# Keys and receptance in one bank, all state reads on GpSimd, a shorter warm-up and new orders

## The chip, the cores and the metric

The kernel runs on one core of a Trainium2 chip. Its engines are named as in the profile: PE (TensorE, matmul), PEld (its weight loads), DVE (VectorE), ACT (ScalarE), POOL (GpSimd) and SP (SyncE, which issues the DMAs). The metric is the device time of one execution in microseconds (us), as the median of several runs.

## The reference

A "macaron" block over x of 1024 tokens by 256 channels: half a gated feed-forward, an attention of the RWKV-6 kind, and half a feed-forward again with the same weights. Cut to what matters:

```python
x = x + 0.5 * ffn(layernorm(x))
x = x + attn(layernorm(x))
x = x + 0.5 * ffn(layernorm(x))

def ffn(x):                       # weights are integers 0..31, minus 128, by a scale per row; HID = 704
    return qlinear(silu(qlinear(x, gate)) * qlinear(x, up), down)

def attn(x):                      # 32 heads, 4 keys and 8 values each
    delta = shift_by_one_token(x) - x
    z = tanh((x + delta * mu_x) @ Wx1)                  # 5 mixes of rank 32
    mr, mw, mk, mv, mg = z @ Wx2                        # per mix
    r, k, v, g = (x + delta * m) @ W                    # for m, W of each
    w = tanh((x + delta * mw) @ Ww1) @ Ww2 + bw
    decay = exp(-exp(w))
    # per head and token: kv = k (x) v;  o = r . (S + bonus * kv);  S = S * decay + kv
    on = (o - mean(o)) * rsqrt(var(o) + eps) * gn_w + gn_b
    return (on * silu(g)) @ Wo
```

## The kernel before, in words

The 1024 tokens are cut into four quarters of 256 (index h, or u and v from 0 to 7 in the feed-forwards: 0 to 3 the first, 4 to 7 the second). All activations lie with channels on partitions. Each engine runs one list of steps written out by hand as calls (`gate_up(0, 0); ...`); a step waits on semaphores for what it needs and the engines meet nowhere else. The order within each list is therefore the schedule: a step that waits holds back all behind it on its engine.

**Feed-forward of quarter u.** Columns of weights go in six chunks j (the last half as wide). `gate_up(u, j)` on PE (line 362) multiplies the normalised input, split in two parts xhi and xlo, by gate and up weights: eight matmuls of 256 columns. ACT makes `gate` (silu, line 916), DVE `hidden` (line 657), ACT `high_h` (line 926), and POOL `low_h` (line 1068; DVE `low_last` for j = 5). `down(u, j)` on PE (lines 384 and 394) adds into one bank, four matmuls. DVE `scale_down(u)` reads it, POOL `add_ffn(u)` (line 1075) adds it to x. Buffers silu and hf have a ring of three.

**Norms.** `norm_stats(l)` on DVE, `root(l)` on POOL (a power, lines 1056 to 1059), `normalise(l)` on ACT (line 895), `transpose_x(l)` on PE (line 338), then copies by ACT and DVE (`high_x` and `split_x`, or `attn_x`). The first quarter does this in two halves (`half_...`), so that work can start when half of the data has landed.

**Attention of quarter h.** DVE `shift(h)` makes delta and xmu; PE `low_rank(h)` (lines 405 and 408), ACT `low_rank_tanh`, PE `mix_rates(h)` (line 415) and `gate_rate(h)` (439); DVE `scale_delta(h, m)` (736, 731) and POOL `add_x(h, m)` (1081) make the input of each of the five mixes in a ring of four buffers. PE `project_w` (453), `decay_logit` (482) and `project(h, m)` (466) for v, k, r and g; ACT copies them out (`values`, `keys`, `receptance`, `gates`) and makes the decay (`decays`). PE `value_rep(h)` (476) spreads v in four banks, DVE `key_value(h, q)` (752) multiplies by k, DVE `scans(h, q)` (775) run the recurrence, two scans for each of four pairs q. `read_state(h, q)` multiplies the state by r: on DVE (782) for four of the sixteen pairs, on POOL (1095) for twelve. PE `key_sums(h)` (498) sums over keys. `bonus_in` (POOL, 1089), `bonus_sum` (PE, 489), `bonus_out` and `add_bonus` (DVE) add the bonus term. PE `head_mean` and `head_var` (503), DVE `centre`, `head_scale`, `gate_o`, ACT `squares`, `head_std`, `norm_affine`, PE `output` (522), and DVE `add_attn` finish the quarter.

**Banks.** Group 0 is five banks taken in turn by all steps on PE but four kinds; bank 5 is for down, 6 for the first transposes and the decay, 7 for the other transposes, `key_sums` and `output`. A step that takes a bank waits until its last reader is through.

**ACT's tables.** silu and tanh are in one set, exp and ln in another; each change is a load (line 859).

**The front.** SP issues x, the weights and tables in one queue. The gate and up weights come in three parts (`WGU_PARTS`), converted from integers by ACT (0 and 2, line 871) and DVE (1, line 592). PE multiplies zeros in the meantime (`warm_up`, line 315: three matmuls of 512 columns and one of 256, each two instructions in the trace).

Of the kernel before, what the change touches and what calls it, by code (L numbers as in the profile page):

```python
# [49 lines left out]
WARM_UP = 3  # L50
# [24 lines left out]
def macaron(nc, x, wgu, wd, table, sdown, wx1, wx2, wr, wk, wv, wg, ww1, ww2, wo, ident, rep, selector, out):  # L75
# [3 lines left out]
    with ctx:  # L79
# [66 lines left out]
        kt = sb("kt", [P, 2, TQ])  # L146
        rt = sb("rt", [P, 2, TQ])
# [142 lines left out]
        def _(pe):  # L290
# [31 lines left out]
            def half_transpose(s):  # L322
                pe.wait_ge(xn_ready if s else half_xn, 1)
                b = take_next(6, ("half_xT", s))
# [902 lines left out]
```

## Time and profile before

| | |
|---|---|
| median of 3 runs | 152.53 us (151.97 to 152.59) |
| the profiled execution | 151.92 us |
| its span, first to last instruction | 150.0 us |
| mean granted TensorE clock | 0.996 |
| busy: PE, PEld, DVE, ACT, POOL | 95%, 79%, 82%, 67%, 61% |
| moved by DMA | 6.33 MB, nearly all in the first 19 us |

An engine is busy while one of its instructions runs; matmuls overlap and their ends are modelled, so PE's busy time says how much it is fed, and the starts of its matmuls say at what pace. The time is 1.9 us more than the span.

### The profile page before, as it was taken

How to read it: one execution, taken by the hardware profiler on the slowest of the kernel's cores; microseconds unless marked ns; L12 is line 12 of the kernel's file. 1: busy time of each engine (PE TensorE's matmuls, PEld its weight loads, DVE VectorE, ACT ScalarE, POOL GpSimd, SP SyncE). 2: the span in 40 equal slices, each digit the busy share in tenths (PEclk: the TensorE clock that was granted, in tenths of full speed). 3: DMA queues.
4: the chain of work that ended last, by engine and by line, in shares of the span. 5: the costliest groups of instructions: out<-in, count | busy, mean ns of one | idle time of the engine just before them, and what ended most of it. 6: DMA issues, size and time to landing. Idle time of an engine off the chain costs nothing.

```text
span 150.0 us, 3091 instructions
## 1 busy us (share of the span) xinstructions
PE 142.6 (95%) x1012; PEld 118.5 (79%) x1012; DVE 123.6 (82%) x274; ACT 100.9 (67%) x211; POOL 91.6 (61%) x115
## 2 busy tenths in 40 slices
PE   6979999999999999999999999999999989999990
PEld 3459999988897688586867858995789779999980
DVE  2258975888899899999999999999999875684673
ACT  3379898767469731673498646794969499966750
POOL 2305868757876967559786049678284725388640
PEclk9999999999999999999999999999999999999998
DMA  4999910000000000000000000000000000001322
GB/s 115 263 346 300 296 42 2 2 0 4 2 0 0 4 0 0 0 4 0 2 0 0 4 0 0 2 0 4 0 0 0 2 4 0 0 0 32 115 70 70
DMA packets 6751, 6.33 MB, mean 42 GB/s; under 512 B 912, under 2 KB 6224, under 8 KB 6736
## 3 DMA queue, kind: packets, MB, share of 16 engines
q1 hardware_dynamic: 6736, 6.14, 14.3%
q8 instruction: 8, 0.13, 0.3%
q14 instruction: 7, 0.06, 0.1%
HBM read 5.09 MB, written 1.05 MB: 41 GB/s over the span
## 4 chain that ended last, share of the span: by engine, by line
PE 63%; DVE 19%; ACT 7%; issue 6%; POOL 3%; DVEq 0%; ACTq 0%; POOLq 0%
PE bank L362 17%; PE bank L466 11%; PE bank L394 10%; DVE state L775 7%; PE bank L315 4%; PE bank L415 3%; PE bank L405 3%; PE bank L522 2%; PE bank L338 2%; ACT xn L895 2%; PE bank L503 2%; DVE hf L657 2%; POOL hlo L1068 1%; PE bank L384 1%; PE bank L408 1%
## 5 line engine op out<-in xcount | busy, mean ns | idle before, releaser
L1068 POOL TENSOR_TENSOR hlo<-hf,hhi 128x256 fp32r<-128x256 f32 x38 | 29.1, 775 | 20.4 <-ACT hhi L926 20.0
L362 PE MATMUL bank<-xhi,wgu_r 128*128 128x256 f32 x176 | 36.6, 289 | 0.3
L362 PE MATMUL bank<-xlo,wgu_r 128*128 128x256 f32 x176 | 35.4, 282 | 0.0
L362 PEld LDWEIGHTS bank<-xhi,wgu_r 128*128 128x128 f32 x176 | 27.2, 188 | 2.3 <-issue 1.5
L657 DVE SCALAR_TENSOR_TENSOR hf<-bank,tab,silu 128x256 f32<-128x256 f32 (+1 forms) x48 | 22.3, 481 | 7.2 <-ACT silu L916 4.6
L362 PEld LDWEIGHTS bank<-xlo,wgu_r 128*128 128x128 f32 x176 | 27.0, 188 | 0.1
L916 ACT ACTIVATE silu<-bank,tab 128x256 f32<-128x256 f32 (+1 forms) x48 | 21.5, 469 | 6.3 <-PE bank L362 4.4
L1081 POOL TENSOR_TENSOR mix<-mix,xlt 128x512 f32<-128x512 f32 x20 | 22.1, 1127 | 4.3 <-DVE mix L736 2.3
L926 ACT ACTIVATE hhi<-hf 128x256 fp32r<-128x256 f32 (+1 forms) x48 | 19.4, 414 | 6.3 <-DVE hf L657 5.2
L775 DVE TENSOR_TENSOR_SCAN state<-bank,state,vrep 128x256 f32<-128x256 f32 x32 | 21.5, 730 | 0.0
L1095 POOL TENSOR_TENSOR vrep<-rt,state 128x512 f32<-128x512 f32 x12 | 15.7, 1309 | 5.1 <-DVE state L775 4.9
L1056 POOL TENSOR_TENSOR rstd<-var_eps,minus_half 128x2 f32<-128x2 f32 x11 | 8.2, 742 | 16.8 <-DVE var_eps L620 16.6
L394 PE MATMUL bank<-wd_r,hhi 128*128 128x256 f32 x80 | 17.7, 303 | 0.0
L394 PE MATMUL bank<-wd_r,hlo 128*128 128x256 f32 x80 | 16.1, 283 | 0.0
L859 ACT ACT_TABLE_LOAD x12 | 15.4, 1283 | 0.2
L895 ACT ACTIVATE xn<-xs,norm_bias,rstd 128x256 f32<-128x256 f32 x22 | 12.0, 595 | 4.6 <-POOL norm_bias L1059 4.6
L394 PEld LDWEIGHTS bank<-wd_r,hhi 128*128 128x128 f32 x80 | 12.7, 189 | 1.2 <-issue 0.7
L394 PEld LDWEIGHTS bank<-wd_r,hlo 128*128 128x128 f32 x80 | 12.3, 188 | 0.1
L736 DVE TENSOR_TENSOR mix<-bank,delta 128x512 f32<-128x512 f32 x16 | 10.3, 682 | 0.9 <-PE bank L415 0.6
L752 DVE TENSOR_TENSOR vrep<-kt,bank 128x512 f32<-128x512 f32 x16 | 10.1, 680 | 0.6 <-PE bank L476 0.6
L1075 POOL TENSOR_TENSOR xs<-xs,ffn_out 128x512 f32<-128x512 f32 x7 | 9.3, 1342 | 2.1 <-DVE ffn_out L701 2.1
L503 PE MATMUL bank<-wgu_int,rept 128*128 128x256 f32 x32 | 8.5, 388 | 0.1
(104 smaller groups left out, 254.7 us busy)
## 6 DMA issues: line engine op xcount, KB each, us to landing
xs<-x SPq DMA_DIRECT2D x3, 256.0 KB, 6.3
out<-xs SPq DMA_DIRECT2D x3, 256.0 KB, 2.1
wgu_int<-wgu SPq DMA_DIRECT2D x1, 640.0 KB, 6.3
wgu_int<-wgu SPq DMA_DIRECT2D x1, 512.0 KB, 4.9
wd_int<-wd SPq DMA_DIRECT2D x1, 384.0 KB, 7.9
xs<-x SPq DMA_DIRECT2D x2, 128.0 KB, 2.1
wgu_int<-wgu SPq DMA_DIRECT2D x1, 256.0 KB, 3.0
wd_int<-wd SPq DMA_DIRECT2D x1, 256.0 KB, 6.5
```

Source lines behind the costliest of these rows:

```text
L362: ins = pe.matmul(to, wgu_r[:, c, w:w + P], part[:, at:at + 2, c, :] if wide else part[:, at, c, :], start=(n == 0 and c == 0), stop=(n == ...
L394: ins = pe.matmul(to, part[:, j, s * P:(s + 1) * P], wd_r[:, j, :], start=(j == 0 and a == 0 and s % SUB == 0), stop=False, skip_group_che ...
L466: ins = pe.matmul(b[0:rows, o * TQ:(o + 1) * TQ], w[:, c, o * P:o * P + rows], mix[:, n % MRING, c, :], start=(c == 0), stop=(c == KC - 1))
L657: dve.scalar_tensor_tensor(hf[rows, n % RING, 0:w], b[rows, at:at + w], col(C_SU + j, rows), silu[rows, n % RING, 0:w], ALU.mult, ALU.mult ...
L775: dve.tensor_tensor_scan(state[:, h % 2, p, 1:TQ + 1], decay, vrep[:, h % 2, q, a, :], state[:, h % 2, p, 0:1], ALU.mult, ALU.add).then_in ...
L859: act.preload_act_table_set(name)
L895: ins = act.activation(xn[:, l % 2, s, :], xs[:, SUB * (l % NQ) + s, :], ACT.Identity, scale=rstd[:, l, s:s + 1], bias=norm_bias[:, l, s:s ...
L916: act.activation(silu[to:to + rows, n % RING, 0:w], b[0:rows, 0:w], ACT.Silu, scale=col(C_SG + j, slice(0, rows))).then_inc(silu_ready, 1)
L926: act.activation(hhi[rows, j, 0:w], hf[rows, n % RING, 0:w], ACT.Copy).then_inc(hhi_ready, 1)
L1068: pool.tensor_tensor(hlo[:, j, 0:w], hf[:, n % RING, 0:w], hhi[:, j, 0:w].bitcast(fp32), ALU.subtract).then_inc(hlo_ready, 1)
L1081: pool.tensor_tensor(mix[:, n % MRING, :, :], mix[:, n % MRING, :, :], xlt[:, :, TQ * h + 1:TQ * (h + 1) + 1], ALU.add).then_inc(mix_ready, 1)
L1095: pool.tensor_tensor(vrep[:, h % 2, q, :, :], rt[:, h % 2, :].unsqueeze(1).to_broadcast([P, 2, TQ]), state[:, h % 2, 2 * q:2 * q + 2, 0:TQ ...
```

## The change

- The warm-up has two matmuls of 512 columns in place of three, and the filler behind the second half transpose goes. That transpose goes to bank 7, so the two halves no longer share a bank.
- The weights come in four parts (the third part is cut in two), the third issued ahead of x(1), and ACT converts parts 0, 2 and 3.
- project(h, "k") and project(h, "r") fill the two halves of one bank. Only r signals; ACT copies both halves at once into one tile `krt` and then makes rb from the second half. So k is there when r is.
- All sixteen `read_state` are on POOL.
- ACT loads the silu table first of all.
- The lists of PE, DVE, ACT and POOL are in another order.

```diff
-WARM_UP = 3
+WARM_UP = 2
...
-WGU_PARTS = ((0, 256), (256, 768), (768, WGU))
+WGU_PARTS = ((0, 256), (256, 768), (768, 1024), (1024, WGU))
...
-        kt = sb("kt", [P, 2, TQ])
-        rt = sb("rt", [P, 2, TQ])
+        krt = sb("krt", [P, 2, 2, TQ])
+        kt, rt = krt[:, :, 0, :], krt[:, :, 1, :]
...
             def half_transpose(s):
-                b = take_next(6, ("half_xT", s))
+                b = take_next(6 + s, ("half_xT", s))
...
-                keep_busy(1, TQ)
+                if s == 0:
+                    keep_busy(1, TQ)
...
             def project(h, m):
-                b = take_next(0, (m, h))
-                for o, rows in enumerate(outs):
+                b = bank[fills["k", h][0]] if m == "r" else take_next(0, (m, h))
+                for o, rows in enumerate(outs, int(m == "r")):
...
-                done(ins, (m, h))
+                if m != "k":
+                    done(ins, ("k" if m == "r" else m, h))
...
             def key_sums(h):
-                for reader in (1, 0):
-                    pe.wait_ge(read_ready[reader],
-                               sum(((a, q) in POOL_READS) == reader for a in range(h + 1) for q in range(PAIRS)))
+                pe.wait_ge(read_ready, PAIRS * (h + 1))
...
             def keys(h):
                 b = full(act, ("k", h))
                 if h >= 2:
                     act.wait_ge(rbk_ready, h - 1)
-                    act.wait_ge(scan_ready, HV * (h - 1))
-                act.activation(kt[:, h % 2, :], b[:, 0:TQ], ACT.Copy).then_inc(k_ready, 1)
-
-            def receptance(h):
...
                     act.wait_ge(key_summed, PAIRS * (h - 1))
-                act.activation(rt[:, h % 2, :], b[:, 0:TQ], ACT.Copy).then_inc(r_ready, 1)
-                act.activation(rb[:, h % 2, :], b[:, 0:TQ], ACT.Identity, scale=col(C_BONUS)).then_inc(rb_ready, 1)
+                act.activation(krt[:, h % 2, :, :], halves(b[:, :]), ACT.Copy).then_inc(k_ready, 1)
+                act.activation(rb[:, h % 2, :], b[:, TQ:2 * TQ], ACT.Identity, scale=col(C_BONUS)).then_inc(rb_ready, 1)
...
             load(tab[:, :], table, tab_in)
+            load_wgu(2)
             load_x(1)
-            load_wgu(2)
+            load_wgu(3)
```

The new lists where the prediction speaks of them (lines kept whole, others left out):

```python
# PE
gate_up(1, 1); gate_up(1, 2); gate_up(1, 3); gate_up(1, 4); down(0, 2); transpose_x(2); down(0, 3)
down(0, 4); down(0, 5); gate_up(1, 5); gate_up(2, 0); gate_up(2, 1); transpose_x(3); gate_up(2, 2)
gate_up(2, 3); gate_up(2, 4); down(1, 0); down(1, 1); down(1, 2); down(1, 3); transpose_x(4); down(1, 4)
...
project_w(0); gate_rate(0); gate_up(3, 5); transpose_x(5); project(0, "v"); project(0, "k")
project(0, "r"); down(3, 0); value_rep(0); down(3, 1); decay_logit(0); down(3, 2); low_rank(1)
down(3, 3); down(3, 4); mix_rates(1); project(0, "g"); transpose_x(6); project_w(1); bonus_sum(0)
project(1, "v"); down(3, 5); project(1, "k"); project(1, "r"); decay_logit(1); gate_rate(1)
value_rep(1); low_rank(2); key_sums(0); mix_rates(2); project(1, "g"); gate_rate(2); bonus_sum(1)
project_w(2); head_mean(0); project(2, "v"); project(2, "k"); project(2, "r"); value_rep(2); head_var(0)
transpose_x(7); decay_logit(2); project(2, "g"); key_sums(1); low_rank(3); head_mean(1); mix_rates(3)
output(0); project_w(3); head_var(1); project(3, "v"); gate_rate(3); project(3, "k"); transpose_x(8)
project(3, "r"); value_rep(3); decay_logit(3); gate_up(4, 0); gate_up(4, 1); gate_up(4, 2); output(1)
...
key_sums(3); gate_up(5, 1); head_mean(3); output(2); down(4, 3); down(4, 4); down(4, 5); head_var(3)
...
down(6, 0); down(6, 1); down(6, 2); down(6, 3); gate_up(7, 2); down(6, 4); down(6, 5); gate_up(7, 3)
gate_up(7, 4); gate_up(7, 5); down(7, 0); down(7, 1); down(7, 2); down(7, 3); down(7, 4); down(7, 5)
# DVE
half_stats(0); half_stats(1); half_split(0); pads(); carry(0); half_split(1); middle_weights()
norm_stats(1); hidden(0, 0); hidden(0, 1); down_weights(0); norm_stats(2); split_x(1); hidden(0, 2)
...
hidden(3, 5); norm_stats(6); low_last(3); key_value(0, 0); key_value(0, 1); key_value(0, 2)
...
key_value(2, 0); key_value(2, 1); key_value(2, 2); key_value(2, 3); head_scale(0); carry(2); shift(3)
# ACT
load_silu(); half_normalise(0); weights(0); half_normalise(1); half_high_x(0); half_high_x(1)
weights(2); gate(0, 0); gate(0, 1); weights(3); high_h(0, 0); normalise(1); high_h(0, 1); gate(0, 2)
...
gates(3); high_h(4, 1); high_h(4, 2); high_x(5); squares(2); head_std(2); high_h(4, 3); gate(4, 4)
norm_affine(2); gate(4, 5); gate(5, 0); gate(5, 1); high_h(4, 4); high_h(4, 5); squares(3); high_h(5, 0)
# POOL
read_state(0, 0); add_x(1, "w"); add_x(1, "v"); add_x(1, "k"); add_x(1, "r"); read_state(0, 1)
bonus_in(1); read_state(0, 2); read_state(0, 3); add_ffn(3); add_x(1, "g"); root(7); add_x(2, "w")
add_x(2, "v"); add_x(2, "k"); read_state(1, 0); add_x(2, "r"); read_state(1, 1); read_state(1, 2)
add_x(2, "g"); read_state(1, 3); read_state(2, 0); add_x(3, "w"); add_x(3, "v"); add_x(3, "k"); root(8)
add_x(3, "r"); bonus_in(2); add_x(3, "g"); bonus_in(3); read_state(2, 1); read_state(2, 2)
...
low_h(6, 3); low_h(6, 4); add_ffn(5); low_h(7, 0); low_h(7, 1); add_ffn(6); low_h(7, 2)
```

## Rows read from the trace of the kernel before

**Rows 1.** Busy time of each engine from 45 to 118 us (instructions in brackets), granted clock.

```profile
45.00:118.00 73.00, 72.56 (x491) 56.14 (x492) 71.00 (x144) 47.23 (x93) 48.17 (x50) 1.00 0.00 1
```

**Rows 2.** Chain that ended last: start us, length us, engine and line, instructions merged.

```profile
56.10 4.33 PE bank L466 x20
...
64.06 0.56 PE bank L408 x8
64.62 0.64 PE bank L439 x8
...
67.05 1.08 PE bank L415 x16
68.13 0.99 PE bank L498 x8
...
78.92 1.07 PE bank L476 x8
...
123.54 4.28 PE bank L362 x36
```

**Rows 3.** Matmuls of PE in order of time: start us, length us, in brackets idle before.

```profile
30.16 0.40 PE L394 MATMUL bank<-wd_r,hlo 128*128 128x256 f32 x2
30.85 0.66 PE L338 MATMUL bank<-idt,xn 128*128 128x128 f32 x4 [0.30 <-ACT xn L895]
...
62.96 1.10 PE L405 MATMUL bank<-xmu,wx1s 128*128 128x256 f32 x4 [0.21 <-DVE hf L657]
...
104.14 1.65 PE L476 MATMUL bank<-vt,rept 32*128 32x512 f32 x8
...
122.21 0.47 PE L384 MATMUL bank<-wd_r,hhi 128*128 128x256 f32 x2 [0.41 <-DVE hhi L668]
```

**Rows 4.** Weight loads of PE's warm-up in order of time (start us, length us).

```profile
4.88 0.34 PEld L315 LDWEIGHTS bank<-vrep 128*128 128x128 f32 x1 [0.52 <-issue]
5.54 0.19 PEld L315 LDWEIGHTS bank<-vrep 128*128 128x128 f32 x1 [0.32 <-issue]
5.97 0.19 PEld L315 LDWEIGHTS bank<-vrep 128*128 128x128 f32 x1 [0.24 <-issue]
```

**Rows 5.** All engines, 4 to 11 us, in order of time.

```profile
4.07 0.47 SPq L1118 DMA_DIRECT2D wgu_int<-wgu  x1
...
4.73 0.60 ACT L881 ACTIVATE xn<-xs,norm_bias,rstd 128x256 f32<-128x256 f32 x1 [2.73 <-POOL norm_bias L1050]
...
7.09 0.62 ACT L871 ACTIVATE wgu_r<-wgu_int 128x512 fp32r<-128x512 int32 x1
...
7.62 0.59 ACT L881 ACTIVATE xn<-xs,norm_bias,rstd 128x256 f32<-128x256 f32 x1
...
8.73 0.38 ACT L886 ACTIVATE xhi<-bank 128x256 fp32r<-128x256 f32 x1 [0.53 <-PE bank L328]
...
9.15 0.42 DVE L627 TENSOR_TENSOR xlo<-bank,xhi 128x256 fp32r<-128x256 f32 x1 [1.49 <-ACT xhi L886]
...
10.65 0.30 PEld L362 LDWEIGHTS bank<-xhi,wgu_r 128*128 128x128 f32 x2 [0.26 <-DVE wgu_r L592]
```

**Rows 6.** Groups by line and shape: busy us, mean ns of one, idle before.

```profile
L1081 POOL TENSOR_TENSOR mix<-mix,xlt 128x512 f32<-128x512 f32 x20 | 22.1, 1127 | 4.3 <-DVE mix L736 2.3 <-DVE mix L731 2.1
...
L1095 POOL TENSOR_TENSOR vrep<-rt,state 128x512 f32<-128x512 f32 x12 | 15.7, 1309 | 5.1 <-DVE state L775 4.9
L859 ACT ACT_TABLE_LOAD x12 | 15.4, 1283 | 0.2
...
L1075 POOL TENSOR_TENSOR xs<-xs,ffn_out 128x512 f32<-128x512 f32 x7 | 9.3, 1342 | 2.1 <-DVE ffn_out L701 2.1
...
L1089 POOL TENSOR_TENSOR wd_int<-rb,kt 128x256 f32<-128x256 f32 x4 | 2.9, 725 | 0.0
...
L782 DVE TENSOR_TENSOR vrep<-rt,state 128x512 f32<-128x512 f32 x4 | 2.7, 677 | 0.0
```

**Rows 7.** DMA issues: KB, us from issue to landing.

```profile
wgu_int<-wgu SPq DMA_DIRECT2D x1, 640.0 KB, 6.3
```

More of the change, by code:

```diff
@@ L533, in _ @@
-            down(2, 2); down(2, 3); mix_rates(0); down(2, 4); gate_up(3, 2); gate_up(3, 3); gate_up(3, 4)
-            transpose_x(5); down(2, 5); project_w(0); gate_rate(0); decay_logit(0); project(0, "v"); project(0, "k")
-            value_rep(0); low_rank(1); down(3, 0); mix_rates(1); transpose_x(6); project(0, "r"); down(3, 1)
-            down(3, 2); down(3, 3); project(0, "g"); project(1, "v"); project(1, "k"); project_w(1); gate_up(3, 5)
-            value_rep(1); low_rank(2); gate_rate(1); decay_logit(1); bonus_sum(0); down(3, 4); down(3, 5)
@@ L538, in _ @@
-            mix_rates(2); key_sums(0); project(1, "r"); project(1, "g"); head_mean(0); project(2, "v")
-            project(2, "k"); gate_rate(2); project_w(2); bonus_sum(1); head_var(0); transpose_x(7); value_rep(2)
-            project(2, "r"); decay_logit(2); project(2, "g"); output(0); low_rank(3); key_sums(1); mix_rates(3)
-            head_mean(1); gate_rate(3); project_w(3); transpose_x(8); project(3, "v"); head_var(1); project(3, "k")
-            project(3, "r"); bonus_sum(2); gate_up(4, 0); gate_up(4, 1); gate_up(4, 2); output(1); gate_up(4, 3)
@@ L543, in _ @@
-            gate_up(4, 4); key_sums(2); value_rep(3); decay_logit(3); head_mean(2); down(4, 0); down(4, 1)
-            bonus_sum(3); transpose_x(9); head_var(2); project(3, "g"); down(4, 2); down(4, 3); gate_up(4, 5)
-            gate_up(5, 0); output(2); gate_up(5, 1); gate_up(5, 2); key_sums(3); gate_up(5, 3); head_mean(3)
-            down(4, 4); transpose_x(10); down(4, 5); head_var(3); gate_up(5, 4); gate_up(5, 5); gate_up(6, 0)
-            gate_up(6, 1); gate_up(6, 2); down(5, 0); output(3); down(5, 1); down(5, 2); gate_up(6, 3); down(5, 3)
@@ L823, in _ @@
-            scale_delta(0, "w"); scale_delta(0, "v"); scale_delta(0, "k"); low_last(2); hidden(3, 2)
-            scale_delta(0, "r"); scale_down(2); hidden(3, 3); hidden(3, 4); scale_delta(0, "g"); norm_stats(6)
-            shift(1); key_value(0, 0); key_value(0, 1); key_value(0, 2); key_value(0, 3); scans(0, 0)
-            scale_delta(1, "w"); scale_delta(1, "v"); scale_delta(1, "k"); scans(0, 1); scans(0, 2); scans(0, 3)
-            scale_delta(1, "r"); shift(2); read_state(0, 0); hidden(3, 5); key_value(1, 0); key_value(1, 1)
@@ L828, in _ @@
-            key_value(1, 2); key_value(1, 3); low_last(3); scale_delta(1, "g"); carry(1); read_state(0, 2)
-            scale_down(3); bonus_out(0); scale_delta(2, "w"); scale_delta(2, "v"); add_bonus(0); scale_delta(2, "k")
-            norm_stats(7); scale_delta(2, "r"); scans(1, 0); centre(0); scans(1, 1); scans(1, 2); bonus_out(1)
-            scale_delta(2, "g"); scans(1, 3); head_scale(0); key_value(2, 0); key_value(2, 1); gate_o(0); shift(3)
-            read_state(1, 1); key_value(2, 2); add_attn(0); carry(2); key_value(2, 3); norm_stats(8); add_bonus(1)
@@ L846, in _ @@
+            scale_down(5); hidden(6, 3); hidden(6, 4); hidden(6, 5); hidden(7, 0); low_last(6); hidden(7, 1)
+            hidden(7, 2); scale_down(6); hidden(7, 3); hidden(7, 4); hidden(7, 5); low_tail(3); low_tail(4)
+            low_last(7); add_last()
         @block.scalar
```

132 lines of the change are left out of this document (57 added, 75 removed).

## The prediction

> **What bounds the kernel now.** I read the busy time by engine first: from 45 to 118 us PE is busy for 72.56 of 73.0 us and DVE for 71.00, POOL for 48.17 and ACT for 47.23 [rows 1]. PE's busy time can hide stalls, so I went on to the chain and the timeline and looked at the pace. The reader is to see that PE keeps one pace nearly everywhere: 36 matmuls of 256 columns in 4.28 us, 0.119 each [rows 2], so a gate_up of eight takes 0.95; 20 matmuls of the projections in 4.33 us, 0.217 each [rows 2], so a project of v or g (eight) takes 1.73 and one of k or r (four) 0.87. PE is the bound, in its own order, from the first gate_up to the last down; DVE is the second bound in the middle, with 2 us to spare in 73.
>
> So the time is the start of gate_up, plus PE's work, plus PE's few waits, plus the tail behind the last down. The change leaves PE's work alone after the warm-up: the same matmuls, and k and r still take four each. Only the first term and the waits can move.
>
> PE's waits in the middle are few: 0.30 at transpose_x(4), 0.21 at low_rank(2), 0.41 at down(5,5) [rows 3]. The ends of matmuls are modelled and late: ahead of transpose_x(4) two matmuls start at 30.16, the next could at 0.119 each start at 30.40, and it starts at 30.85, 0.45 where the row says 0.30. With 0.15 more for each the three are 1.4. The value_rep at 104.14 takes 1.65 [rows 3] against 1.07 of another [rows 2], because its banks come free one at a time: 0.6. Together 2.0.
>
> **The start: -1.5.** The third warm-up matmul is two instructions, started at 4.88 and 5.54; the one after starts at 5.97 [rows 4]. The intervals, 0.66 and then 0.43 for the same 512 columns, show the clock going from its half level (1.2 GHz) to its full one (2.4 GHz) between 4.88 and 5.54. Without them the two instructions of 256 columns start at 4.88 and take at most 0.43 each, so the first transpose goes at about 5.6 (its xn is ready at 4.73 + 0.60 = 5.33 [rows 5]); 0.8 earlier than now. That alone frees nothing: PE then waited for the second xn, which ACT made at 7.62 to 8.21, behind the first xhi and the 0.62 us copy of weight part 0 at 7.09 [rows 5]. The new order puts that copy right behind the first xn: 5.33 to 5.95, second xn to 6.54, 1.67 earlier. xhi(1) starts 0.52 behind xn(1) now (8.21 to 8.73), so at 7.06, with xhi(0) (0.38) just before it, and ends at 7.44. Then DVE: xlo(0) ends at about 7.4; pads and the first carry, now between the two halves, take about 0.5 (pads and the 0.62 us copy of weight part 1 fill 9.57 to 10.65 now, so pads are 0.46); xlo(1) runs 7.9 to 8.35 where it ended at 9.57; the weight copy is done at 9.0. gate_up(0,1), which started at 10.65 after waiting for that copy [rows 5], starts when gate_up(0,0) is through: first lo matmul 8.4, six matmuls, 9.1 to 9.15. That is 1.5 earlier. The silu table is loaded once at the front in place of twice; the second load lay between xhi(1) and the first gate, which waited for PE in the end, so I price it at nothing on the path.
>
> **What takes some of it back at once: +0.3.** ACT now has weight part 3 (three quarters to half as long again as the 0.62 us copy, say 0.9) and high_h(0,0) (0.4) between gate(0,1) and normalise(1). PE reaches transpose_x(1) at 9.15 + 4 x 0.95 = 12.95; ACT: PE is through gate_up(0,1) at 10.3, the gate takes 0.4 (as the xhi copy [rows 5]), then 0.9 + 0.4 + 2 x 0.59 gives 13.2. A wait of 0 to 0.6, taken as 0.3. The data: weight part 2 of 640 KB was issued at 4.07 [rows 5] and landed 6.3 later [rows 7], at 10.4. The same bytes now come in two parts with one more issue (0.47) ahead of the second, so its latest landing is about 10.9, when ACT comes to it. x(1) is behind 256 KB more; at 640 KB in 6.3 us or faster it costs DVE nothing to 1 us of norm_stats(1), which has 1.5 in hand.
>
> **Old waits: -2.0.** transpose_x(4) now stands behind gate_up(2,4) and in front of down(1,4), 0.47 later in PE's order, which covers its 0.45. low_rank(2) no longer stands behind a value_rep that runs as hidden(3,5) comes late: gate_up(3,5) is early. value_rep(3) goes right behind projection r(3) and in front of any gate_up(4), so its banks are free. down(5,5) is moved far behind low_last(5). I take all four away; if the neighbours bring the same waits back, 0.
>
> **k and r in one bank.** project(h,k) no longer signals; the joint copy follows r. On ACT two copies become one of double width: the copy of one half took 0.38 [rows 5], so the joint one is between 0.38 and 0.76; a gain of 0 to 1.5 in all on an engine that is not the bound: nothing. But key_value(h) and bonus_in(h) now wait for r, that is for add_x(h,r) on POOL and 0.87 of PE more. For h=0 DVE fills this with hidden(3,5), norm_stats(6) and low_last(3), which it otherwise does later.
>
> **Reads on POOL.** Four reads leave DVE, 4 x 0.677 = 2.7, and come to POOL, 4 x 1.309 = 5.2 [rows 6], which has 25 us idle in the middle [rows 1]. Idle in sum is not idle in place. The tight place is head 1: POOL's order is add_x(1,r), read_state(0,1), bonus_in(1), read_state(0,2), read_state(0,3), add_ffn(3), add_x(1,g). bonus_in(1) waits for ACT's copies behind project(1,r), and all behind it on POOL waits too. From the end of project(1,r): ACT 1.1 (0.6 and 0.4 and latency), bonus_in 0.72, two reads 2.6, add_ffn 1.34, add_x 1.13 [rows 6]: 6.9. PE between project(1,r) and project(1,g): decay_logit and gate_rate 0.64 each, value_rep 1.07, low_rank(2) 1.66 (62.96 to 64.62), key_sums 0.99, mix_rates 1.08 [rows 2, 3]: 6.1. PE waits 0.8, with 0.4 if POOL runs at its quickest and 1.9 if it runs at its slowest: **+0.8**.
>
> The Trainium skill (GPSIMD Engine Reference, section Engine selection) advises against this move: two-input elementwise work is about twice as slow there as on VectorE. The rows agree, 1.309 against 0.677. By it alone, were POOL the bound, the four reads would cost 2.5 net; by PE's bound they cost what the tight place costs.
>
> **Head 2, 3 and the tail.** low_rank(3) waits for shift(3), which stands on DVE behind four key_value(2), head_scale(0) and carry(2). From the first result of value_rep(2) (0.5 after it starts) DVE needs 4 + 1 + 3 operations, each at most the 0.677 of its read [rows 6], 5.4, so 5.9; PE has value_rep 1.07, head_var 0.87, a transpose 0.44, decay_logit 0.64, project g 1.73, key_sums 0.99: 5.7. If DVE comes late from its scans the wait is more, up to 1.5; I take **+0.6**. At down(4,5) ACT has a table load of 1.28 [rows 6] between norm_affine(2) and gate(4,5), and high_h(4,4) and (4,5) behind two more gates; low_last(4) follows these. Between 0 (hidden) and 1.3, **+0.6**. In the tail add_ffn(6) (1.34) now stands in front of low_h(7,2); PE has 3.3 from down(6,5) to down(7,2) (two gate_ups 0.95 each, a half one, two downs) for scale_down 0.68, add_ffn 1.34 and low_h, half as wide as the add_x of 1.13 [rows 6] and so at most that: 3.2 at most, covered. **+0.1** for a tight place.
>
> **The sum.** -1.5 + 0.3 - 2.0 + 0.8 + 0.6 + 0.6 + 0.1 = -1.1; rounded to -1.0, as no place between was costed to a tenth. The profiled execution takes 151.92 with a span of 150.03 and would take 150.9, span 149.0. The median of the three runs is 152.53, 0.6 above the profiled one, so the median after is 151.5. About 0.5% (0.76 us) is what a measurement tells from no change: faster means under 151.8, slower over 153.3.
>
> **Rivals.** (1) *All waits go as planned.* DVE has 2.7 less and 2 to spare, so the waits at heads 1 to 3 may be near 0: -1.5 - 2.0 + 0.9 = -2.6, 149.9. For it: DVE is the co-bound that was relieved. Against: the waits above follow from lists that are fixed. 0.15. (2) *The front is given back.* Old waits return under other names (-0.5 in place of -2.0) and the rest stands: about +0.4, 152.9; with half of them back, 152.2. For it: from 45 to 118 us both PE and DVE are full, so an earlier start meets the same DVE. 0.23. (3) *Slower: POOL's queue head.* Each bonus_in(h) now waits for projection r of its own head with reads and add_x queued behind it. If POOL runs as slowly as its worst reads and this happens at heads 1, 2 and 3, each costs 1.9 in place of 0.8: 3 x 1.9 - 0.8 = +4.9 over the forecast, 156; it decides against the change from the second such wait on (-1.0 + 1.1 + 1.9 = +2.0, 154.5). This is the case in which the advice on VectorE against GpSimd, quoted above, would hold. Against it: for h=2 and 3 bonus_in stands further down. 0.13. (4) *The clock.* If the shorter warm-up left PE at half level, gate_up(0,j) would take 1.7 in place of 0.95, and two of them cost all the front gives. The interval rows put the rise ahead of 5.54 [rows 4], within even the shorter warm-up and its transposes; 0.04: 153 to 155. The Trainium skill (TensorE: Matmul & The Clock Gate, section What's actually happening) has the throttled state as the default, which activity releases; the rows agree, with the half level at first and the full one from 5.54.
>
> **Chances.** Forecast 0.45 (own range 150.7 to 152.0), rivals 0.15, 0.23, 0.13, 0.04. Faster: 0.15 + 0.8 of 0.45 + a quarter of rival 2 = 0.56; same: the rest of the forecast and most of rival 2, 0.26; slower 0.18. The range takes in rival 1 and rival 2, 149.9 to 153.3, and leaves out rivals 3 and 4.
>
> **What would show it.** gate_up(0,1) at 9.1 to 9.2 with PE intervals of 0.12 behind it; xn(1) ending near 6.5; transpose_x(1) near 13.0 to 13.3; project_w(0) 1.5 to 1.7 earlier than now; a wait of 0.4 to 1.0 at key_sums(0) or project(1,g) put down to POOL; one of 0.6 at low_rank(3) put down to DVE's xmu; DVE busy 2.5 to 3 less. Wrong would be: weight parts that land after ACT comes to them, PE waits of over 1.5 in 60 to 85 us, or intervals of 0.2 after 5.6.

## The result and the profile after

The changed kernel takes **150.27 us** (median of 4 executions, 150.02 to 150.61) against 152.25 us of the kernel before in the same comparison: ratio **0.9874** [0.9839, 0.991], faster by 1.26%. Forecast were 151.5 us and a range of 149.9 to 153.3; the time is inside it, 1.2 us under the forecast and just under the 150.7 to 152.0 that the forecast by itself allowed. The profiled executions took 150.37 and 151.92 us, their spans are 148.5 and 150.0. Single executions of some kernels below lie over 1.5% above the fastest of the same kernel; the ratios leave those out, the medians do not.

Windows view of the changed kernel, the stretch of [rows 1] (us, then busy time of PE, PEld, DVE, ACT, POOL, granted clock, DMA share, GB/s):

```profile
45.00:118.00 73.00, 72.71 (x484) 54.45 (x483) 69.09 (x137) 48.99 (x92) 49.61 (x53) 1.00 0.01 1
```

PE is as full as before, DVE has 1.9 us less in this stretch, POOL 1.4 more. PE still bounds the kernel in its own order.

Timeline of PE in the changed kernel, its start and its last matmuls (start us, length us, in brackets idle before):

```profile
5.42 0.44 PE L328 MATMUL bank<-idt,xn 128*128 128x128 f32 x2
...
7.43 0.48 PE L363 MATMUL bank<-xhi,wgu_r 128*128 128x256 f32 x2 [0.56 <-ACT xhi L878]
...
8.80 0.40 PE L363 MATMUL bank<-xhi,wgu_r 128*128 128x256 f32 x2
...
13.01 0.66 PE L339 MATMUL bank<-idt,xn 128*128 128x128 f32 x4
...
144.25 0.47 PE L385 MATMUL bank<-wd_r,hhi 128*128 128x256 f32 x2
```

The last two in the kernel before:

```profile
14.54 0.60 PE L338 MATMUL bank<-idt,xn 128*128 128x128 f32 x4
...
145.80 0.48 PE L384 MATMUL bank<-wd_r,hhi 128*128 128x256 f32 x2
```

Timeline of ACT, same stretch; it answers to [rows 5]:

```profile
4.76 0.60 ACT L873 ACTIVATE xn<-xs,norm_bias,rstd 128x256 f32<-128x256 f32 x1 [2.55 <-POOL norm_bias L1034]
5.27 0.61 ACT L863 ACTIVATE wgu_r<-wgu_int 128x512 fp32r<-128x512 int32 x1
5.79 0.58 ACT L873 ACTIVATE xn<-xs,norm_bias,rstd 128x256 f32<-128x256 f32 x1
...
10.82 0.85 ACT L863 ACTIVATE wgu_r<-wgu_int 128x768 fp32r<-128x768 int32 x1 [0.39 <-DMA wgu_int<-wgu]
```

The second xn ends at 6.37 where it ended at 8.21, and gate_up(0,1) starts at 8.80 where it started at 10.65: 1.85 earlier. transpose_x(1) starts at 13.01, before at 14.54, so 1.53 is left. The 0.3 between is ACT: its last weight part is now late by its load (idle 0.39, released by the DMA), and the copy, an hhi and two xn follow before PE gets the tile. At the very end the last down(7,5) starts at 144.25, before at 145.80: 1.55 earlier. **In these two profiled executions the whole gain is there at 13 us, and the 130 us behind it change it by 0.02.** The start is not the same in every execution: kernels below with this same start reach transpose_x(1) at 12.55 to 13.40 us.

What happens in those 130 us has changed all the same. At head 1, PE in the changed kernel:

```profile
62.65 2.12 PE L478 MATMUL bank<-vt,rept 32*128 32x512 f32 x8
64.71 1.13 PE L406 MATMUL bank<-xmu,wx1s 128*128 128x256 f32 x4
...
68.26 2.00 PE L467 MATMUL bank<-mix,wgs 128*128 128x256 f32 x8
```

and POOL, same kernel:

```profile
62.80 0.73 POOL L1072 TENSOR_TENSOR wd_int<-rb,krt 128x256 f32<-128x256 f32 x1 [2.17 <-ACT rb L959]
63.49 2.32 POOL L1078 TENSOR_TENSOR vrep<-krt,state 128x512 f32<-128x512 f32 x2
65.77 1.29 POOL L1059 TENSOR_TENSOR xs<-xs,ffn_out 128x512 f32<-128x512 f32 x1
67.01 1.10 POOL L1065 TENSOR_TENSOR mix<-mix,xlt 128x512 f32<-128x512 f32 x1
```

value_rep(1) takes 2.12 against 1.07 of another [rows 2]: one of its banks is released by ACT's rb copy, another by DVE's scale_delta(1,g). The eight matmuls show no idle time in brackets; only the length tells it. POOL's queue, add_x(1,g) last, ends at 68.11, and project(1,g), which waits for it, starts at 68.26.

### The profile page after: what moved, and what is told of

Its sections match the earlier page's. It is cut to its first block, busy times and chain, and to the rows that moved or that the text cites. A ratio compares the mean times of both kernels' runs of the same rounds, so it can differ in the third digit from the quotient of the medians.

```text
span 148.5 us, 3072 instructions
## 1 busy us (share of the span) xinstructions
PE 141.8 (96%) x1008; PEld 116.9 (79%) x1008; DVE 118.9 (80%) x270; ACT 99.7 (67%) x207; POOL 93.1 (63%) x119
## 4 chain that ended last, share of the span: by engine, by line
PE 67%; DVE 9%; issue 8%; POOL 5%; DMA 4%; ACT 2%; SPq 2%; DVEq 0%; POOLq 0%; ACTq 0%
PE bank L363 21%; PE bank L467 12%; PE bank L395 10%; DMA wgu_int<-wgu 4%; PE bank L522 4%; PE bank L339 4%; PE bank L478 3%; POOL vrep L1078 3%; SPq L1101 2%; PE bank L416 2%; PE bank L503 2%; POOL hlo L1052 2%; PE bank L406 2%; DVE vrep L751 2%; ACT xn L887 2%
## 5 line engine op out<-in xcount | busy, mean ns | idle before, releaser
L1052 POOL TENSOR_TENSOR hlo<-hf,hhi 128x256 fp32r<-128x256 f32 x38 | 28.2, 757 | 21.4 <-ACT hhi L918 21.3
L1078 POOL TENSOR_TENSOR vrep<-krt,state 128x512 f32<-128x512 f32 x16 | 19.3, 1216 | 6.4 <-DVE state L774 6.4
L1065 POOL TENSOR_TENSOR mix<-mix,xlt 128x512 f32<-128x512 f32 x20 | 21.5, 1094 | 2.1 <-DVE mix L735 1.8
L918 ACT ACTIVATE hhi<-hf 128x256 fp32r<-128x256 f32 (+1 forms) x48 | 18.7, 411 | 2.8 <-DVE hf L656 1.5
L751 DVE TENSOR_TENSOR vrep<-krt,bank 128x512 f32<-128x512 f32 x16 | 10.0, 681 | 0.6 <-PE bank L478 0.5
L614 DVE BATCH_NORM_STATS2 stats<-xs 128x6 f32<-128x256 f32 x22 | 8.2, 416 | 1.8 <-DMA xs<-x 1.0
```

The costliest lines, as they stand in the source:

```text
L918: act.activation(hhi[rows, j, 0:w], hf[rows, n % RING, 0:w], ACT.Copy).then_inc(hhi_ready, 1)
L1052: pool.tensor_tensor(hlo[:, j, 0:w], hf[:, n % RING, 0:w], hhi[:, j, 0:w].bitcast(fp32), ALU.subtract).then_inc(hlo_ready, 1)
L1065: pool.tensor_tensor(mix[:, n % MRING, :, :], mix[:, n % MRING, :, :], xlt[:, :, TQ * h + 1:TQ * (h + 1) + 1], ALU.add).then_inc(mix_ready, 1)
L1078: pool.tensor_tensor(vrep[:, h % 2, q, :, :], rt[:, h % 2, :].unsqueeze(1).to_broadcast([P, 2, TQ]), state[:, h % 2, 2 * q:2 * q + 2, 0:TQ ...
```

## The experiments

Ratios are to the kernel before, measured in the same comparison.

**1. Start or the rest.** front_only is the kernel before with the start of the changed one; all_but_front is the changed kernel with the old start. The start also takes in the bank of the second half transpose, the order of the loads and DVE's first steps, which are left out here.

```diff
-WARM_UP = 3
+WARM_UP = 2
...
-WGU_PARTS = ((0, 256), (256, 768), (768, WGU))
+WGU_PARTS = ((0, 256), (256, 768), (768, 1024), (1024, WGU))
...
-                keep_busy(1, TQ)
+                if s == 0:
+                    keep_busy(1, TQ)
...
-half_normalise(0); half_high_x(0); weights(0); half_normalise(1); half_high_x(1)
+load_silu(); half_normalise(0); weights(0); half_normalise(1); half_high_x(0); half_high_x(1)
...
```

> The kernel before with the front of the change alone: two warm-up matmuls, no filler behind the second half transpose, that transpose into bank 7, four weight parts with the third issued ahead of x(1), the silu table first, and the first steps of ACT and DVE in the new order. Theory A (the lead of the front is carried by PE to the end, the rest of the change is neutral in sum): transpose_x(1) near 13.0 in place of 14.54 us and 1.2 to 1.5 us less in all, ratio 0.990 to 0.992. Theory B (both PE and DVE are full in the middle, so the lead is given back there, and the gain of the whole change comes from DVE's relief and the orders): transpose_x(1) as early, but under 0.5 us less in all, ratio 0.997 to 1.0.

> The changed kernel with the front of the kernel before: three warm-up matmuls, both fillers, both half transposes in bank 6, three weight parts, the silu table at the first gate, the first steps in the old order. Theory A: it loses all of the lead of 1.5 us; what is left against the kernel before is 0.3 to 0.8 us, ratio 0.995 to 0.998. Theory B: it keeps most of the 2 us, ratio 0.988 to 0.991.

front_only: 151.08, **0.9909** [0.9886, 0.9931], span 149.0. all_but_front: 152.17, **0.9989** [0.9963, 1.0015], span 149.9. The start alone gives 1.4 us, as theory A had it, and everything else together, reads, joint bank and all new orders, 0.2 with an interval around nothing, less even than theory A left it. The 0.35% between front_only and the whole (0.9874) is not resolved, as their intervals overlap.

The lead is not carried whole, though. front_only reaches transpose_x(1) at 12.55, 1.99 ahead of the kernel before, and gate_up(1,1) at 16.26 against 17.37, 1.11 ahead. Between them lies gate_up(1,0), where PE waits for ACT's high_x(1) and then for DVE's split_x(1). Both have their old places there, high_x(1) behind high_h(0,2) and split_x(1) behind hidden(0,2); the new lists have them ahead of these. PE in front_only:

```profile
15.45 0.50 PE L363 MATMUL bank<-xlo,wgu_r 128*128 128x256 f32 x2 [0.31 <-DVE xlo L638]
```

The 1.1 left at 16 us is kept for the 130 us behind it: the last down(7,5) leads by 1.07. The changed kernel gets through gate_up(1,0) without a wait (14.93 to 15.89).

**2. The joint bank.** apart gives k and r a bank and a copy each again, all orders as changed.

```diff
-b = bank[fills["k", h][0]] if m == "r" else take_next(0, (m, h))
+b = take_next(0, (m, h))
...
-act.activation(krt[:, h % 2, :, :], halves(b[:, :]), ACT.Copy)
+act.activation(krt[:, h % 2, 0, :], b[:, 0:TQ], ACT.Copy)
+b = full(act, ("r", h))
+act.activation(krt[:, h % 2, 1, :], b[:, 0:TQ], ACT.Copy)
```

> The changed kernel with keys and receptance in a bank each and a copy each, as before; all orders are those of the changed kernel. Theory A (the joint bank lies off the path, and is worth nothing either way): within 0.3 us of the changed kernel, ratio 0.985 to 0.990. Rival (ScalarE now copies keys and receptance once in place of twice, and what it saves, 0.1 to 0.2 us a head, is on the path of head 1, where value_rep(1) waits for it): 0.5 to 1 us slower than the changed kernel, ratio 0.991 to 0.994.

151.4, **0.9956** [0.9932, 0.998], span 149.7: 1.2 us slower than the changed kernel, and the intervals do not touch. The theory on record (nothing) fell. PE and its weight loads in apart:

```profile
48.13 1.77 PE L477 MATMUL bank<-vt,rept 32*128 32x512 f32 x8
...
48.78 0.29 PEld L477 LDWEIGHTS bank<-vt,rept 32*128 32x128 f32 x2 [0.35 <-ACT krt L957]
```

In the changed kernel:

```profile
47.94 1.14 PE L478 MATMUL bank<-vt,rept 32*128 32x512 f32 x8
```

value_rep(0) takes 1.77 in place of 1.14. It fills four banks of a ring of five: with k and r apart the last of them is k's own, whose copy ends only at 48.74; with k and r together it is v's, whose copy ended at 46.46. The lag behind the changed kernel is 0.19 ahead of value_rep(0), where nothing of the edit has acted yet, 0.67 at 54 us and still 0.68 at 94; value_rep(3) adds 0.14 (1.28 in place of 1.14). At value_rep(1) and (2) it doesn't grow. The rival asked for 0.5 to 1 us at head 1: the direction was right, the time is above that, and the place was not: ACT's copy counts by the bank it frees, at head 0.

The last 0.4 is no bank. It comes from DVE's gate_o(1), a product of two tiles in SBUF, and from where it falls beside a read on POOL. POOL and DVE in apart:

```profile
98.70 1.21 POOL L1079 TENSOR_TENSOR vrep<-krt,state 128x512 f32<-128x512 f32 x1
98.73 1.73 DVE L802 TENSOR_TENSOR wgu_int<-wgu_int,sg 128x512 f32<-128x512 f32 x1
```

In the changed kernel:

```profile
98.05 0.68 DVE L803 TENSOR_TENSOR wgu_int<-wgu_int,sg 128x512 f32<-128x512 f32 x1
98.07 1.71 POOL L1078 TENSOR_TENSOR vrep<-krt,state 128x512 f32<-128x512 f32 x1
```

Whichever of the two starts second takes about the time of both. In apart it is DVE, by 0.03 us, so output(1), which needs the product, starts at 100.51 against 99.56 (a lag of 0.95), and key_value(3,3), 1.66 later than in the changed kernel, frees a bank that gate_up(4,3) takes (a lag of 1.2). So of the 1.2 us some 0.6 are banks, 0.4 are this meeting, and 0.2 lie ahead of both. Experiment 4 is about such meetings.

**3. The reads.** reads_pool is the kernel before with its four DVE reads moved to POOL. reads_back is the changed kernel with reads (0,0), (0,2), (1,1) and (2,1) on DVE; all four leave POOL's list, and two of the four places on DVE are shown.

```diff
 # reads_back, DVE's list
-scans(0, 3); bonus_out(0); scale_down(3); shift(2);
+scans(0, 3); read_state(0, 0); bonus_out(0); scale_down(3); shift(2); read_state(0, 2);
...
```

> The kernel before with all sixteen state reads on POOL and nothing else: the four reads leave DVE's list and stand in POOL's list beside those of the same head. Theory A: within 0.5 us of the kernel before, ratio 0.997 to 1.003. Theory B: 1.5 us or more faster, 0.990 or less. Theory C (the four reads block POOL's queue, 1.2 to 1.5 us each, and PE waits at key_sums and projections): slower by 1 to 3 us, ratio 1.007 to 1.02.

> The changed kernel with four of its sixteen state reads put back on DVE, (0,0) and (0,2), (1,1) and (2,1), each behind the last scans of its head or one step later. Theory A (DVE is not what PE waits for): the time of the changed kernel within 0.5 us, ratio to the kernel before 0.985 to 0.991. Theory B (DVE's relief of 2.7 us is the gain): 1.5 to 2.5 us more than the changed kernel, ratio 0.997 to 1.003. The wait at head 1 on POOL's list would fall by one read, 1.2 us, in both.

reads_pool: 153.7, **1.0069** [1.0046, 1.0091]: in the old order the move costs 1.1, the bottom of theory C's 1 to 3, though not at key_sums or a projection. 0.6 of it is at down(4,5), whose wait (0.41 at 122.21 in [rows 3]) grows:

```profile
122.80 0.47 PE L384 MATMUL bank<-wd_r,hhi 128*128 128x256 f32 x2 [0.97 <-DVE hhi L666]
```

reads_back: 156.9, **1.0285** [1.0244, 1.0327], six executions of 156.05 to 158.47: some 6 us over the changed kernel, which neither theory had. DVE in reads_back:

```profile
59.33 1.49 DVE L783 TENSOR_TENSOR vrep<-krt,state 128x512 f32<-128x512 f32 x1
...
62.66 2.15 DVE L719 SCALAR_TENSOR_TENSOR xmu<-delta,tab,xlt 128x256 f32<-128x256 f32 x2
64.73 1.74 DVE L783 TENSOR_TENSOR vrep<-krt,state 128x512 f32<-128x512 f32 x1
...
66.47 0.74 DVE L732 TENSOR_TENSOR mix<-bank,delta 128x256 f32<-128x256 f32 x2
```

POOL, same kernel:

```profile
63.17 1.35 POOL L1087 TENSOR_TENSOR vrep<-krt,state 128x512 f32<-128x512 f32 x1
64.49 1.44 POOL L1068 TENSOR_TENSOR xs<-xs,ffn_out 128x512 f32<-128x512 f32 x1
```

DVE's read, 0.677 in [rows 6], takes 1.49 and 1.74, and the xmu pair 2.15 in place of 0.88. Both have two inputs in SBUF, and lie beside POOL instructions of the same kind. So scale_delta(1,g) starts at 66.47 in place of 62.85, and value_rep(1) needs the bank that it frees. PE, same kernel:

```profile
67.27 2.07 PE L478 MATMUL bank<-vt,rept 32*128 32x512 f32 x2 [3.72 <-DVE mix L732]
69.27 2.07 PE L406 MATMUL bank<-xmu,wx1s 128*128 128x256 f32 x4
```

and its windows:

```profile
66.00:70.00 4.00, 2.73 (x4) 1.14 (x5) 3.63 (x9) 0.00 (x0) 1.09 (x1) 0.53 0.00 0
70.00:75.00 5.00, 5.00 (x38) 2.55 (x37) 2.79 (x10) 1.63 (x4) 0.89 (x2) 0.70 0.01 3
```

PE stands 3.7 us; then four matmuls of low_rank(2) take 2.07 against 1.13, because the granted clock of 66 to 70 us is 0.53 and of 70 to 75 us 0.70: so the lower level (1.2 GHz) for most of it; from 75 to 85 us it is 1.00 again. The loss, some 6 us, is well above the wait alone.

**4. Is it POOL beside DVE, or the order?** rate_later moves gate_rate(1) behind value_rep(1) and low_rank(2), and scale_delta(1,g) behind the four key_value(1), so that no bank of value_rep(1) waits for scale_delta(1,g). bonus_later puts POOL's bonus_in(1) behind the reads (0,2) and (0,3). both_later does both, and reads_back_rate_later is reads_back with the edit of rate_later.

```diff
 # rate_later, PE
-decay_logit(1); gate_rate(1); value_rep(1); low_rank(2); key_sums(0);
+decay_logit(1); value_rep(1); low_rank(2); gate_rate(1); key_sums(0);
 # rate_later, DVE
-scale_delta(1, "g"); key_value(1, 0); key_value(1, 1); key_value(1, 2); key_value(1, 3);
+key_value(1, 0); key_value(1, 1); key_value(1, 2); key_value(1, 3); scale_delta(1, "g");
 # bonus_later, POOL
-read_state(0, 1); bonus_in(1); read_state(0, 2); read_state(0, 3); add_ffn(3);
+read_state(0, 1); read_state(0, 2); read_state(0, 3); bonus_in(1); add_ffn(3);
```

> The changed kernel with gate_rate(1) behind value_rep(1) and low_rank(2) on PE, and scale_delta(1,g) behind the four key_value(1) on DVE, so that no bank of value_rep(1) waits for scale_delta(1,g). Theory A (the bank coupling and POOL's list are two waits at the same place, each covers the other): value_rep(1) takes 1.1 in place of 2.1 us, PE then waits for the reads at key_sums(0) and for add_x(1,g), and the time is that of the changed kernel within 0.3 us, ratio to the kernel before 0.985 to 0.990. Theory B (the bank is the only wait of head 1): 0.7 to 1.0 us faster than the changed kernel, ratio near 0.981.

> The changed kernel with bonus_in(1) moved behind read_state(0,2) and (0,3) on POOL, so that these reads do not wait for the copies of head 1. Theory A: POOL's idle of 2.2 us in front of bonus_in(1) goes and the reads end about 3 us earlier, but PE stands in value_rep(1) for the bank meanwhile: the changed kernel's time within 0.3 us, ratio 0.985 to 0.990. Theory B (POOL's list is what PE waits for): 0.5 to 1 us faster.

> Both moves. Theory A: both covers are gone, PE reaches project(1,g) 0.7 to 1.0 us earlier and keeps it: ratio 0.980 to 0.983. Theory B (DVE's list from 63 to 73 us is as long as before, so the lead is lost at the projections of head 2): PE early at project(1,g) and level again by 80 us, ratio 0.985 to 0.989.

> The kernel of the run reads_back (four reads on DVE in the new order, 6 us slower than the changed kernel) with the same move of gate_rate(1) and scale_delta(1,g). Theory A (its 6 us are PE standing 4.3 us in value_rep(1) for a bank that scale_delta(1,g) frees, and the half clock behind that): at most 2 us slower than the changed kernel, ratio to the kernel before 0.985 to 1.000, granted clock near 1 again. Theory B (DVE cannot carry the reads in this order): 4 us or more slower than the changed kernel, ratio over 1.01.

rate_later: 150.05, **0.9886** [0.9856, 0.9916], no different from the changed kernel. PE in it:

```profile
61.75 1.14 PE L478 MATMUL bank<-vt,rept 32*128 32x512 f32 x8
...
65.51 1.07 PE L498 MATMUL bank<-vrep,rept 128*32 128x512 f32 x8 [0.35 <-POOL vrep L1078]
...
67.80 1.99 PE L467 MATMUL bank<-mix,wgs 128*128 128x256 f32 x8
```

value_rep(1) is back at 1.14, and most of the saved 1.0 comes again, 0.35 ahead of key_sums(0) and some 0.25 ahead of project(1,g), both on POOL. This execution was ahead by 0.33 from 13 us on; at project(1,g) it leads by 0.46, so the edit was worth 0.1. **POOL's queue is the next wait of head 1, and in the changed kernel the bank wait stands in front of it and hides it.** What a shorter queue would gain is not shown: each run here that lets POOL's reads go earlier also moves them beside DVE's shift(2).

bonus_later: 156.21 (154.42 to 156.85), **1.0249** [1.0195, 1.0303]; both_later: 152.46, 1.0043 [1.0016, 1.0069]; reads_back_rate_later: 154.25, 1.0156 [1.0118, 1.0194]. bonus_later and both_later missed both of their theories, which had them level with the changed kernel or better. reads_back_rate_later came out at the time of its theory B: value_rep(1) is back at 1.14, but low_rank(2) then waits for the late xmu, and the granted clock falls again. PE at low_rank(2) in both_later, then in reads_back_rate_later:

```profile
64.34 1.13 PE L406 MATMUL bank<-xmu,wx1s 128*128 128x256 f32 x4 [1.31 <-DVE xmu L717]
```

```profile
64.86 1.13 PE L406 MATMUL bank<-xmu,wx1s 128*128 128x256 f32 x4 [1.97 <-DVE xmu L719]
```

In bonus_later POOL's queue was to get shorter. Its reads no longer wait for ACT, so they start early, beside shift(2). DVE in bonus_later (both_later has 1.39, 2.15 and 1.23 for the same three):

```profile
61.31 1.40 DVE L711 TENSOR_TENSOR delta<-xlt 128x512 f32<-128x512 f32 x1
62.75 2.15 DVE L717 SCALAR_TENSOR_TENSOR xmu<-delta,tab,xlt 128x256 f32<-128x256 f32 x2
64.83 1.23 DVE L764 COPY state<-state 128x8 f32<-128x8 f32 x1
```

The same three in the changed kernel, where POOL stands idle from 60.6 to 62.8:

```profile
60.93 0.69 DVE L711 TENSOR_TENSOR delta<-xlt 128x512 f32<-128x512 f32 x1
61.65 0.88 DVE L717 SCALAR_TENSOR_TENSOR xmu<-delta,tab,xlt 128x256 f32<-128x256 f32 x2
62.45 0.17 DVE L764 COPY state<-state 128x8 f32<-128x8 f32 x1
```

DVE needs 3.0 us more for the same three in bonus_later. DVE's instructions with one input in PSUM keep their time beside POOL: in the changed kernel the four key_value(1) (L751, 0.68 each) and the scans (0.73) behind these three run beside POOL's reads, add_ffn(3) and add_x(1,g).

The deciding run leaves POOL's order as in bonus_later and adds one wait:

```diff
 # bonus_gated, POOL, ahead of read_state(0, 2)
+pool.wait_ge(scaled_ready, mix_number(1, "g") + 1)
```

> The kernel bonus_later with one wait more: POOL starts its reads (0,2) and (0,3) only when VectorE has written scale_delta(1,g). In bonus_later POOL's three reads ran from 59.84 to 63.75 beside VectorE's shift(2), whose subtraction took 1.40 us in place of 0.69 and whose two multiply-adds 1.07 us each in place of 0.44; TensorE then stood 2.5 us in value_rep(1) and 9 us ran at the lower clock level. Theory A (the two engines' instructions with two inputs in SBUF take turns): with the reads moved behind, the multiply-adds of shift(2) take 0.44 each again, scale_delta(1,g) starts before 63.5, the clock stays at its upper level, and only the later add_ffn(3) and add_x(1,g) are left, 0.5 to 1.5 us over the changed kernel: 150.8 to 151.8, ratio 0.991 to 0.997, though POOL's queue waits longer. Rival (POOL's order itself, with bonus_in(1) and add_ffn(3) late, is what costs): no better than bonus_later, 156, ratio 1.02 or more.

151.18, **0.994** [0.9916, 0.9965]. Making POOL wait 3 us took nearly 5 us off bonus_later. DVE, then POOL, in bonus_gated:

```profile
61.88 0.88 DVE L717 SCALAR_TENSOR_TENSOR xmu<-delta,tab,xlt 128x256 f32<-128x256 f32 x2
...
63.08 0.76 DVE L730 TENSOR_TENSOR mix<-bank,delta 128x256 f32<-128x256 f32 x2 [0.23 <-PE bank L440]
```

```profile
63.91 2.32 POOL L1080 TENSOR_TENSOR vrep<-krt,state 128x512 f32<-128x512 f32 x2 [3.05 <-DVE mix L730]
```

xmu is back at 0.44 each, scale_delta(1,g) starts at 63.08, and what is left, 1.0 over the changed kernel, is for the most part PE's wait of 0.69 for add_x(1,g) ahead of project(1,g). Theory A held, the rival (POOL's order itself) did not. The Trainium skill (SBUF — State Buffer, section SBUF: two separate sides) states that VectorE and GpSimd share one pair of ports, taken for a whole instruction, by VectorE only where it has two SBUF inputs or a 2-port mode. The rows agree: subtraction, multiply-add and product wait for the rest of a POOL instruction, or POOL for them where they start first (98.05 above), and instructions with an input in PSUM do not.

**5. The warm-up.**

```diff
-WARM_UP = 2
+WARM_UP = 3        # warm3; 0 in warm0
```

> The changed kernel with three warm-up matmuls of 512 columns again in place of two. Theory A (the first transposes wait for TensorE to get through its warm-up, not for the normalised tokens): the third matmul takes 0.85 us, so the first transpose starts at 6.2 to 6.4 in place of 5.42, the first matmul of gate_up(0,0) at 8.2 in place of 7.43, and 0.4 to 0.8 us of it reach the end: 150.7 to 151.1, ratio to the kernel before 0.990 to 0.993. Rival (the start of the changed kernel is now set by the loads of the gate and up weights, the third part being ready for ScalarE only at 10.8): the later start is taken up before the first transposes of query tile 1, nothing reaches the end: 150.3, ratio 0.987.

> The changed kernel with none of the warm-up matmuls of 512 columns; the one of 256 columns ahead of each transpose stays. Theory A (the normalised tokens set the transposes, and the warm-up only has the granted clock up by then; in the changed kernel it reached its full level by 4.8, after 1.6 us of matmuls): the transposes start at 5.4 as before but at the lower level, as does the start of gate_up(0,0), which costs 0.4 to 1.2 us: 150.7 to 151.5, ratio 0.990 to 0.995. Rival (the warm-up buys nothing): 150.2, ratio 0.987.

warm3: 150.93, **0.9919** [0.9892, 0.9945]: 0.7 slower than the changed kernel, as theory A had it. warm0: 152.38, **1.0022** [0.9995, 1.0049]: 2.3 slower by the ratios, more than the 1.2 that theory A allowed, and as slow as the kernel before. PE in warm0:

```profile
5.36 0.69 PE L328 MATMUL bank<-idt,xn 128*128 128x128 f32 x2 [2.85 <-ACT xn L873]
...
7.89 0.77 PE L363 MATMUL bank<-xhi,wgu_r 128*128 128x256 f32 x2 [0.57 <-ACT xhi L878]
8.46 0.63 PE L363 MATMUL bank<-xlo,wgu_r 128*128 128x256 f32 x2
...
10.59 0.58 PE L363 MATMUL bank<-xhi,wgu_r 128*128 128x256 f32 x2
11.01 0.40 PE L363 MATMUL bank<-xlo,wgu_r 128*128 128x256 f32 x2
```

The transposes start when they did (5.36 against 5.42), so a warm-up of two doesn't delay them. (The "1.6 us of matmuls" in the expectation should be 3.5: the first starts at 1.30.) But up to 10.59 the pairs follow each other every 0.43 in place of every 0.24, about the ratio of PE's two levels, and only then at full pace: the eighth pair starts at 11.01 against 9.51 in the changed kernel. (The windows view shows 1.00 for this stretch and 0.993 for the run; the intervals say what PE did.) 1.1 of these 1.5 reach the end of the profiled span; the other 1.2 of the median are not in this profile and stay open. Two is the best of the three numbers of warm-up matmuls that ran. No run of any experiment beat the changed kernel by more than its interval; rate_later comes level with it.

## Why the prediction was right, and where not

- **Start, -1.5.** Measured -1.85 at gate_up(0,1). The order of the steps was right: xn(1) ends at 6.37 (6.54 forecast), xhi(1) at 7.28 (7.44), gate_up(0,1) starts at 8.80 (9.1 to 9.15). Mis-sized: xhi(0) was put just ahead of xhi(1), but it runs from 6.28, as soon as ACT is free, so xlo(0) ends at 7.09 and not 7.4, the pads behind it are done by 7.6, and xlo(1) starts at 7.52 and not 7.9. The shorter warm-up is 0.7 of the gain (warm3).
- **Taken back, +0.3.** Right in this execution: 0.3, through ACT. The load of the last weight part was late by 0.39 at 10.82, where 10.9 was worked out. It is not fixed: front_only has the same part at 10.27 without a wait for the load, and transpose_x(1) at 12.55 right behind the matmul ahead of it. The size is near by luck.
- **Old waits, -2.0.** Half right. Three are gone (1.5) and transpose_x(4) keeps 0.29 of 0.45. But one of the three was taken for another step. The wait at 122.21 [rows 3] is not down(5,5): the instruction comes right behind transpose_x(10) and ahead of head_var(3), so by PE's old list it is down(4,5), and down(5,5) starts at 132.71 without a wait (rows below). That down(5,5) moves far behind low_last(5) therefore removed nothing, and the sum has the same step twice, once as a wait that goes (0.56) and once as a wait that comes (+0.6, further down). Small waits are left, 0.1 to 0.35 ahead of PE instructions near 71.6, 73.4, 78.3, 88.7, 120.1 and 121.9, some 1.5 in sum, which no step had. The kernel before has about as much that the list left out as well: 0.4 inside gate_rate(3) at 89.3, and 0.1 to 0.3 near 51.8, 77.4, 102.0, 134.0 and 135.2. PE in the kernel before, around 122.21:

```profile
121.20 0.60 PE L338 MATMUL bank<-idt,xn 128*128 128x128 f32 x4
...
132.71 0.40 PE L384 MATMUL bank<-wd_r,hhi 128*128 128x256 f32 x2
```

- **k and r in one bank, nothing.** Wrong: the changed kernel without it is 1.2 us slower (apart), some 0.6 of it by banks. I looked at ACT's copies and at who waits for r, and not at the ring of banks, in which one fill less lets value_rep(0) end on a bank that was free at 46.46 and not at 48.74. The other 0.6 is not the bank's (experiment 2).
- **Head 1, +0.8.** Right in size, wrong in name. PE loses 1.0 in value_rep(1) to two late banks; the POOL queue behind it costs 0.6 where the bank wait is gone (rate_later), and shows nothing while the bank wait covers it.
- **low_rank(3), +0.6, and down(4,5), +0.6.** Both are nearly nothing: low_rank(3) starts at 82.94 without a wait (the second xmu ends at 82.89, so it is tight), down(4,5) at 117.79. Both were bounds from 0 upward, taken in the middle, and both came out at the bottom.
- **Tail, +0.1.** Right: 144.25 against 145.80, nothing lost.
- **DVE 2.5 to 3 less.** It is 4.7 less over the span. Four reads are 2.7; another 1.4 is xmu, 0.656 on average before and 0.481 after: one pair of before had met POOL's add_ffn(1) and two low_h and taken 2.28 in place of 0.88. That row stood in the trace of before; seen, it would have priced the reads by what runs beside them:

```profile
33.12 2.28 DVE L718 SCALAR_TENSOR_TENSOR xmu<-delta,tab,xlt 128x256 f32<-128x256 f32 x2
```

The sum was -1.1 (-1.0 rounded) and is -1.55 from profile to profile; 0.33 of the difference arises at the start. The median was forecast 1.2 too high, and 0.7 of that is not the kernel: I added 0.6 for the median over the profiled time, as before had it, and the changed kernel's median lies 0.1 under its profiled time. Behind 13 us the forecast had +0.1 and the traces have -0.02, and that this agrees is luck. As measured the terms there add up to -0.7 (1.7 of old waits gone, 1.0 at head 1, nothing at low_rank(3), down(4,5) and the tail), so 0.7 is spent elsewhere and was not isolated; and without the joint bank, priced at nothing, the middle would have cost about 1 us (experiment 2). What the forecast was made of, a start that is kept and a middle that gives about what it takes, held, as front_only and all_but_front show.

Rival 2 (front given back) is out: the front alone keeps 1.4. Rival 1 (all waits as planned, 149.9) lay nearer in time, 0.4 away, but not by its reason, as waits came at head 1 and in small ones. Rival 3, POOL's queue, does exist, and in a form that was not foreseen: not its own slowness but DVE's beside it is what costs, up to 6 us. In the old order moving the reads costs 1.1; in the new one the way back to DVE costs 6. The advice of the Trainium skill (GPSIMD Engine Reference, section Engine selection) against two-input work on GpSimd agrees with the first and not with the second. Rival 4, the clock, is out for two warm-up matmuls and true for none.

## What to carry to other kernels

When PE bounds a kernel, a start made earlier is kept to the end as far as the next steps of the other engines come earlier too: 1.5 us of 1.5 here, 1.1 of 2.0 in front_only, where two steps left in their old places on ACT and DVE took the rest within 4 us. Look for it first, as it was worth more here than all reordering. Before moving elementwise work between VectorE and GpSimd, list what each does in the same microseconds: of two instructions with both inputs in SBUF the second to start waits for the first, and one with an input in PSUM doesn't. A wait that an experiment removes may only uncover the next one, so read what ends last behind it before trying; count a bank in a shared ring as a release time, not as space; and name a row's step by the program's list before giving a reason for it.

## What the runs showed of the hardware

- DVE beside POOL: subtraction 128x512 0.69 to 1.40 us, multiply-add 128x256 0.44 to 1.07 (mean of a pair), product 128x512 0.68 to 1.49, 1.73 and 1.74, a copy of 128x8 0.17 to 1.23. POOL's read, 1.18 by itself, took 1.35 in reads_back and 1.71 in the changed kernel at 98.07. With an input in PSUM DVE's instructions stay at 0.68 and 0.73.
- After PE had stood 3.7 us (reads_back) or 2.0 (reads_back_rate_later, at low_rank(2)) the granted clock from 66 to 70 us was 0.53 and 0.51, and back at 1.00 from 75 us; four matmuls took 2.07 in place of 1.13. A wait of 1.3 us (both_later, at low_rank(2)) left it at 1.00.
